# First attention of a two-layer cross-attention: the place of the second projection of a group, and of the transposes of the maxima

### Which function is being tuned?

```
k = (ctx @ k_w + k_b), v = (ctx @ v_w + v_b)            # 32 x 1500 x 256, 16 heads of 16
scores = einsum('bhqd,bhkd->bhqk', q, k) * scale        # 56 x 1500 a head
attn = softmax(where(mask, scores, lowest))             # exp(scores - max) / sum
out = einsum('bhqk,bhkd->bhqd', attn, v)                # then projection, layer norm, MLP
```

### Which lines change?

Each group now has three places for a projection, behind the score tiles of the maxima (BEHIND_MAX), behind the exp tiles (BEHIND_EXP) and behind PV (BEHIND_PV). Value pieces 1, 3 and 5 and key pieces 1 and 4 go from behind the exp tiles to behind PV. Key pieces 2 and 5 go from behind the maxima to behind the exp tiles. The transposes of the maxima stand behind PV in even units, those with value projections, and in odd units where they stood, ahead of PV. ScalarE and VectorE take their copies in the matching order. The number of instructions of each kind stays as it was.

```diff
-    V_AT = {(1, 0): 0, (1, 1): 1, (2, 0): 2, (2, 1): 3, (3, 0): 4, (3, 1): 5}
-    K_AT = {(0, 0): 0, (0, 1): 1, (1, 0): 2, (2, 0): 3, (2, 1): 4, (3, 0): 5}
+    BEHIND_MAX, BEHIND_EXP, BEHIND_PV = range(3)
+    V_AT = {(1, BEHIND_MAX): 0, (1, BEHIND_PV): 1, (2, BEHIND_MAX): 2, (2, BEHIND_PV): 3, (3, BEHIND_MAX): 4,
+            (3, BEHIND_PV): 5}
+    K_AT = {(0, BEHIND_MAX): 0, (0, BEHIND_PV): 1, (1, BEHIND_EXP): 2, (2, BEHIND_MAX): 3, (2, BEHIND_PV): 4,
+            (3, BEHIND_EXP): 5}
...
@@ ScalarE
-                        if u == 0 and (ss, 1) in V_AT and batch_in(i, b + 1):
-                            copy_values(i, b, V_AT[ss, 1])
                         if ss == 3 and unit_in(i, v + 1):
                             act.wait_ge(s_mt, UPI * i + v + 2)
                             nc.scalar.copy(stack_q[(v + 1) % 4][96:100].rearrange("p (a h) q -> p a h q", h=2),
                                            ex[0][96:100, :].rearrange("p (a h q) -> p a h q", a=4, h=2)[:, :, :, 0:LQ]
                                            ).then_inc(s_neg, 1)
+                        if u == 0 and (ss, BEHIND_PV) in V_AT and batch_in(i, b + 1):
+                            copy_values(i, b, V_AT[ss, BEHIND_PV])
...
@@ VectorE
-                        if u == 1 and (ss, 1) in K_AT and batch_in(i, b + 2):
-                            copy_keys(i, b, K_AT[ss, 1])
+                        for at in (BEHIND_EXP, BEHIND_PV):
+                            if u == 1 and (ss, at) in K_AT and batch_in(i, b + 2):
+                                copy_keys(i, b, K_AT[ss, at])
...
@@ TensorE
-                        project(i, v, (ss, 0))
+                        project(i, v, (ss, BEHIND_MAX))
                         if unit_in(i, v):
                             for j in range(3):
                                 exp_scores(i, v, 3 * ss + j)
-                        project(i, v, (ss, 1))
-                        if ss == 3 and unit_in(i, v + 1):
+                        project(i, v, (ss, BEHIND_EXP))
+                        if ss == 3 and v % 2 == 1 and unit_in(i, v + 1):
                             transpose_max(i, v + 1)
                         for j in range(3):
                             if ss > 0 and unit_in(i, v):
                                 use_probs(i, v, 3 * ss - 3 + j)
                             if ss == 0 and unit_in(i, v - 1):
                                 use_probs(i, v - 1, SLOTS - 3 + j)
+                        if ss == 3 and v % 2 == 0 and unit_in(i, v + 1):
+                            transpose_max(i, v + 1)
+                        project(i, v, (ss, BEHIND_PV))
```

More of the change, by code:

```diff
@@ L924, in body @@
                             drain_o(i, v - 1)
-                        if u == 0 and (ss, 0) in V_AT and batch_in(i, b + 1):
-                            copy_values(i, b, V_AT[ss, 0])
+                        if u == 0 and (ss, BEHIND_MAX) in V_AT and batch_in(i, b + 1):
+                            copy_values(i, b, V_AT[ss, BEHIND_MAX])
                         for j in range(3):
@@ L985, in body @@
                                                     negate=True).then_inc(s_mxd, 1)
-                        if u == 1 and (ss, 0) in K_AT and batch_in(i, b + 2):
-                            copy_keys(i, b, K_AT[ss, 0])
+                        if u == 1 and (ss, BEHIND_MAX) in K_AT and batch_in(i, b + 2):
+                            copy_keys(i, b, K_AT[ss, BEHIND_MAX])
                         if pair == 3 and unit_in(i, w):
                             split_max(i, w)
-                        if u == 1 and (ss, 1) in K_AT and batch_in(i, b + 2):
-                            copy_keys(i, b, K_AT[ss, 1])
+                        for at in (BEHIND_EXP, BEHIND_PV):
+                            if u == 1 and (ss, at) in K_AT and batch_in(i, b + 2):
+                                copy_keys(i, b, K_AT[ss, at])
             iterations(dve, body)
```

### What did one profiled run look like?

How to read it: one execution, slowest core, us unless ns; L and a number is a source line. 1 busy time by engine, 2 the same in 40 slices (tenths; PEclk the granted TensorE clock), 3 DMA queues, 4 the chain that set the end, 5 groups by cost and what they waited for, 6 DMA issues and landing times. The chain is left out here.

```text
span 3391.2 us, 103743 instructions
## 1 busy us (share of the span) xinstructions
PE 3089.1 (91%) x43360; PEld 1885.9 (56%) x43360; DVE 1955.7 (58%) x4928; ACT 1471.3 (43%) x3254; POOL 1402.8 (41%) x1106
## 2 busy tenths in 40 slices
PE   2899999999999999968839999999999999999977
PEld 1466666556665556655614555555555555555556
DVE  4344444444444444433226777777777777777745
ACT  0133333333333333331105666666666666666640
POOL 0555555455555555500034445544445544455400
PEclk7999999999999999979868999999999999999985
DMA  5777767667766666640143443444344443444332
GB/s 136 164 160 160 160 159 160 140 157 159 162 160 157 157 151 150 142 115 29 32 127 107 107 109 108 118 115 116 97 113 112 115 116 100 115 109 115 84 91 76
DMA packets 319947, 420.68 MB, mean 124 GB/s; under 512 B 187276, under 2 KB 222732, under 8 KB 319480
## 3 DMA queue, kind: packets, MB, share of 16 engines
q1 hardware_dynamic: 259984, 396.81, 47.0%
q10 hardware_dynamic: 59496, 17.24, 2.6%
HBM read 159.35 MB, written 25.69 MB: 55 GB/s over the span
## 5 line engine op out<-in xcount | busy, mean ns | idle before, releaser
L1405 DVE CUSTOM_DVE_ANT_0 a_mx<-a_mx,a_mask_f 128x500 f32<-128x500 f32 x1536 | 1001.6, 707 | 361.8 <-PE a_mx L1428 361.8
L1346 ACT ACTIVATE a_probs<-a_ex 128x448 f32<-128x448 f32 x1536 | 725.0, 545 | 455.8 <-PE a_ex L1445 455.8
L984 DVE TENSOR_REDUCE a_neg_max<-a_mx 128x1 f32<-128x1500 f32 x256 | 440.4, 1720 | 606.3 <-PE a_mx L1008 606.3
L1445 PE MATMUL a_ex<-a_stack_q,a_stack_k 112*128 112x224 bf16 (+1 forms) x3072 | 551.3, 260 | 0.0
L1442 PE MATMUL a_ex<-a_i,a_stack_m 120*128 120x448 bf16 x1536 | 547.8, 357 | 3.6 <-ACT a_stack_q L1355 0.5
L932 ACT ACTIVATE a_probs<-a_ex 128x448 f32<-128x448 f32 x768 | 363.4, 548 | 411.5 <-PE a_ex L1020 411.4
L1074 PE MATMUL a_pj<-a_ctxt,a_w_sb 128*128 128x512 f32 (+1 forms) x768 | 374.8, 611 | 63.3 <-DVE a_identb L953 38.2
L1060 PE MATMUL a_pj<-a_w_sb,a_ctxt 128*128 128x256 f32 (+1 forms) x1536 | 388.5, 396 | 15.5 <-issue 6.0
L1467 PE MATMUL a_pv<-a_probs,a_v_sb 128*9 128x112 f32 x12288 | 400.1, 260 | 0.0
L1265 POOL TENSOR_SCALAR a_mask_f<-a_mask_f 128x1500 f32<-128x1500 f32 x32 | 127.5, 3986 | 638.4 <-DMA a_mask_f<-in_amask 590.8
L1445 PEld LDWEIGHTS a_ex<-a_stack_q,a_stack_k 112*128 112x128 bf16 (+1 forms) x3072 | 302.1, 98 | 144.4 <-issue 1.1
(11 more groups left out here) (139 smaller groups left out, 3384.1 us busy)
## 6 DMA issues: line engine op xcount, KB each, us to landing
a_stack_k<-a_k_parts SPq DMA_DIRECT2D x384, 375.0 KB
a_ctxt<-in_ctx_t SPq DMA_DIRECT2D x64, 1500.0 KB, 6.3
a_stack_k<-a_mask_p SPq DMA_DIRECT2D x256, 164.1 KB
a_stack_k<-a_k_parts SPq DMA_DIRECT2D x1536, 23.4 KB
a_mask_f<-in_amask SPq DMA_DIRECT2D x64, 328.1 KB
o_t<-a_ot_sb ACTq DMA_DIRECT2D x192, 56.0 KB, 3.1
l_ot<-o_t SPq DMA_DIRECT2D x4, 1792.0 KB, 9.4
a_kmask<-in_kmask SPq DMA_DIRECT2D x32, 187.5 KB, 6.6
```

The source lines that it names most:

```text
L984: nc.vector.tensor_reduce(neg_max[w % 2][:, pair:pair + 1], mx[:, :, 0:CH], AX.XY, ALU.max, negate=True).then_inc(s_mxd, 1)
L1346: nc.scalar.activation(probs[(3 * ss + j) % NP][:], ex[j][:, 0:COLS], ACT.Exp).then_inc(s_exp, 1)
L1405: nc.vector.tensor_tensor_reduce(out=mx[j][:, 0:CH], in0=mx[j][:, 0:CH], in1=mask_f[x][:, c * CH:(c + 1) * CH], scale=1.0, scalar=-3.40282 ...
L1445: mm = nc.tensor.matmul(bank[:, g * 4 * LQ:(g + 1) * 4 * LQ], stack_k[s][0:ROWS_EXP[g], g, keys], stack_q[s][0:ROWS_EXP[g], 4 * g:4 * g + ...
```

### How fast was the old version?

| | before |
|---|---|
| median of 3 runs | 3395.8 us |
| profiled execution, its time / its span | 3393.0 us / 3391.2 us |
| TensorE matmuls busy over the span | 3089.1 us (91%) |
| VectorE busy | 1955.7 us (58%) |
| ScalarE busy | 1471.3 us (43%) |
| GpSimd busy | 1402.8 us (41%) |
| 700 to 1100 us: TensorE busy / granted clock | 377.92 of 400 us / 0.99 |

### Faster or slower?

Change in run time: -1.4%.

The kernel takes 3344.6 us after the change (median of 5 runs, 3338.98 to 3354.36) against 3395.8 us before; the ratio is 0.9855, with a 95% interval of 0.9835 to 0.9876. It is 51 us faster, about twice the 27 us forecast, and outside the range. The profiled execution of after is the slowest of its five, 3354.36 us (span 3352.6 us), so the two traces together show only 38.6 us of the difference.

What follows compares the result with a forecast made beforehand. TensorE was taken to set the pace in the first attention, with only small gaps to win: 28 us gained, up to 3 us back, so 25 to 28 us off 3395.8. Forecast 3369 us, range 3357 to 3385.

Steps and rivals of the forecast that it cites:

- The second key piece of a group waits for VectorE's copy, the transposes of odd units for ScalarE's exp; both waits go, 28 us.: First attention: second key projection's wait for bank pj (16.2 us) and the transposes' wait (8.7 us) go; 28 us in 32 batches.
- The value pieces gain nearly nothing.: Value projections, first attention: only a small gap to win, the second starting 0.05 us after ScalarE's copy of the first ended.
- A new gap of 0.1 us behind the last value piece, 3 us back.: Where the last value projection is followed by the first key projection: about 0.1 us lost a batch, 3 us back.
- The way to a slower kernel: copies that delay the maxima or the next projection by 0.3 us at five places.: Projection copies moved next to the maxima cause 0.3 us delays at five places a batch: 48 us, ending at about 3416.
- Nothing else moves.: First attention: the change alters no work, only the order, so it can win only TensorE's small recurring gaps.

### Why was the prediction wrong in its size?

The forecast was 3369 us, 27 us faster; measured were 3344.6, 51 us faster. **The main cause of the gain is that TensorE no longer stands behind its exp tiles for a bank that VectorE or ScalarE has yet to free or read.** TensorE's work in the first attention falls into steps, each from the start of one group of matmuls to the start of the next. Counted without what single steps have far above the median of their kind (the late part, below), these steps fell from 1318.7 to 1274.1 us, 44.6 us. That alone, taken off 3395.8, is below the forecast range. DMA transfers lay out the keys of each unit for TensorE (the stack loads). With these cut to an eighth, which leaves a late part of 0.5 us or less, the changed order is worth 46 us (3362.7 against 3316.7).

- *The second key piece of a group waits for VectorE's copy, the transposes of odd units for ScalarE's exp; both waits go, 28 us.* The mechanism was right, and the term was sized too low. In the trace after, the wait of the key pieces is gone and that of the transposes stands there once, at 0.3 us. With the key pieces moved alone the regular steps fell by 32.7 us, not 28. The waits were read from the idle times, 0.32 us each; from start to start the exp tiles held TensorE for 1.09 us against 0.72 or 0.63, more than the idle said, since the modelled ends of matmuls overlap the starts that follow. About 4 us went back to the key pieces' own steps. The Trainium skill, page "Perfetto Trace Analysis", section "Summary: the profiler window per engine type", calls the end of a TensorE row an estimated one; the trace agrees, with starts up to 0.16 us ahead of the end of the row before.
- *The value pieces gain nearly nothing.* This step failed. An exp step ahead of a value piece took 0.84 us, and takes 0.72 us ahead of PV: 0.12 us at 93 places, 11 us. With the value side moved alone the regular steps fell by 10.5 us, and with the stack loads cut as well it was 12.6 us faster than the kernel before with the same cut (3350.1 against 3362.7 us). The prediction saw the small gap but put no price on it. TensorE's matmuls listed no idle there: the wait, 0.17 us for ScalarE's copy, stood on the weight loads.
- *A new gap of 0.1 us behind the last value piece, 3 us back.* This failed too, by little. It isn't there: the maxima behind a value piece take 0.75 us, as elsewhere.
- *The way to a slower kernel: copies that delay the maxima or the next projection by 0.3 us at five places.* None of it came with the places chosen. With key pieces 2 and 5 behind the maxima again it did come, 0.23 us at 60 places.
- *Nothing else moves.* This tacit step failed, and it hides the most. Besides the regular steps the stage had 32 us of late ones. Most of that, 26 us, is time in which TensorE had run out of instructions. They come in blocks of 16 KB by DMA, one packet each, and the next block waited behind the stack loads, which fill the DMA engines in the even units. The trace of before listed such waits as "issue", up to 4.5 us long. With those loads cut to an eighth, the late steps fell from 32.3 to 0.5 us and the kernel took 3362.7 us, 32 us less than the kernel before took beside it (3394.6), with no instruction moved. The two halves of the change push this part in opposite directions. With the key pieces moved alone it fell by 25 us and the kernel took 3333.9 us, 62 us less than before; with the value side moved alone it rose by 29 us and the kernel took 3415.9 us, 20 us more. In the whole change the two nearly cancel, 35.5 us late against 32.3. That they do is luck: the forecast knew of neither.

So the 51 us add up like this. The regular steps give 44.6 us, of which 33 are of the key side, 10 to 12 of the value side and about 1 of both together. The late steps take back 3 us, and the rest of the kernel 3 us. The remaining 13 us the pair of traces doesn't hold: the profiled execution of after was 10 us slower than its median, and that of before 3 us faster. What made it slower wasn't shown, as a kernel has one trace.

Why each half moves the late part is only partly shown. At the block border in which the kernel before stood for 4.5 us, the packet of the next block began 4.9 us after the border ahead of it had been passed; in the kernel after and with the keys alone it was 1.2 us, with the values alone 5.3 us, and the stack loads filled the engines in all four. At this border the key side thus changed when the loads stand in front of the block. How fast TensorE uses a block up counts as well: the block ahead of this border lasts it 2.9 us in each of the four, and with the stack loads cut this was the one border at which the kernel before was still late, by 0.45 us. For the value side the likely reason is that exp tiles and PV, 144 weight loads and matmuls, now follow each other in 1.4 us, so that a block is used up sooner while the next is held up; 25.6 of its 61.7 late us are PV steps between exp tiles and a value piece, a place that the kernel before doesn't have. No run varied the density of instructions alone.

### What carries over to other kernels?

Read what a wait costs from start to start, against the same step where nothing waits: the idle listed here was 0.3 us where 0.38 to 0.47 were lost, and a wait of a weight load showed no idle on the matmul at all. Take a reordering apart even when it gains: here one half alone gave 62 us, more than the 51 of the whole, and the other alone cost 20. Add up the rows "issue" of a long unrolled program (23.5 us in the trace before, in a view that the prediction quoted without them), and where DMA traffic fills the engines at the same time, expect an order that looks neutral to move them by tens of microseconds.

### What did the runs show of the hardware that was not expected?

- Instructions share the DMA engines with data. With a DMA share of 1.07 in a window of 10 us, a 16 KB instruction packet started 4.9 us after the border before it, and TensorE stood for 4.5 us. The stage was 32.3 us late with a DMA share of 0.68 from 300 to 1300 us, and 0.5 us late with 0.23. The Trainium skill, page "Runtime: NRT & Kernel Launch", section "Instruction fetch mechanics", says that instructions are refilled in blocks of 16 KiB, 256 instructions, over a DMA queue of the sequencer's own. The trace agrees: packets of 16 KB, and late steps on a grid of 254.4 weight loads and matmuls (that the few missing from 256 are other instructions of TensorE's queue is likely, but was not counted). The section also holds the fetch to be hidden; here it is not while the stack loads run.
- A stall costs more than its length. Behind the 4.47 us the six score tiles of the maxima took 1.45 us instead of 0.82. In that window of 10 us the granted clock was 0.66 on average, between the levels of 1.2 and 2.4 GHz, and 1.00 in the windows before and after. Behind the same border with a gap of 0.83 us the tiles took 0.82. Of the 32.3 late us of that trace, 6.0 are steps within 170 weight loads and matmuls behind a late block border.
